# Half stacks, moved loads and a reordered tail in a fused attention and adapter kernel

**Trace summary.** One profiled execution on the slowest core, in us unless ns is written; L12 is line 12 of the kernel. 1 busy time (PEld: TensorE's weight loads), 2 busy tenths in 40 slices (PEclk: granted clock), 3 DMA queues, 4 the chain that ended last, 5 costly groups with the idle time before them and its releaser, 6 DMA issues.

```text
span 255.2 us, 5815 instructions
## 1 busy us (share of the span) xinstructions
PE 227.1 (89%) x1820; PEld 169.1 (66%) x1820; DVE 207.1 (81%) x902; ACT 187.5 (73%) x410; POOL 86.2 (34%) x116
## 2 busy tenths in 40 slices
PE   0599997979599799999999999999999989998991
PEld 0377665655377577777777867786778667866871
DVE  2577995998559999689688997799778997864996
ACT  2459876976368578987698779877987768678570
POOL 3507032731209803440326033503350530010672
PEclk9999999999689999999999999999999999999998
DMA  4996799977990489669944896489848910000004
GB/s 132 301 384 173 196 241 355 380 266 166 315 366 17 136 211 385 216 168 234 385 154 119 202 384 237 132 161 349 301 134 208 380 43 3 0 4 1 0 27 140
DMA packets 32354, 51.06 MB, mean 200 GB/s; under 512 B 2810, under 2 KB 14491, under 8 KB 31316
## 3 DMA queue, kind: packets, MB, share of 16 engines
q1 hardware_dynamic: 32036, 50.63, 63.6%
q10 hardware_dynamic: 288, 0.07, 0.2%
HBM read 45.41 MB, written 5.28 MB: 199 GB/s over the span
## 4 chain that ended last, share of the span: by engine, by line
PE 57%; DVE 20%; DMA 9%; issue 6%; ACT 2%; SPq 2%; POOL 1%; DVEq 0%; ACTq 0%; POOLq 0%
PE bank L992 17%; PE bank L1080 10%; PE bank L1046 7%; PE bank L1039 6%; DVE F L813 6%; PE bank L1135 5%; DMA F<-in_fside 4%; PE bank L1150 3%; DVE F L825 3%; DMA kparts_dram<-parts 3%; PE bank L1160 1%; DVE u L886 1%; PE bank L1114 1%; DMA kparts_dram<-parts_next 1%; PE bank L1012 1%
## 5 line engine op out<-in xcount | busy, mean ns | idle before, releaser
L813 DVE CUSTOM_DVE_ANT_0 F<-bank,F 128x256 f32<-128x256 f32 x256 | 96.6, 418 | 29.0 <-PE bank L1046 23.8
L550 ACT ACTIVATE PT<-bank 128x512 f32<-128x512 f32 x128 | 73.0, 589 | 18.9 <-PE bank L992 18.1
L992 PE MATMUL bank<-idf,F 128*128 128x128 f32 x512 | 77.8, 274 | 0.7 <-ACT PT L550 0.7
L560 ACT ACTIVATE F<-F,mx 128x256 f32<-128x256 f32 x128 | 57.8, 504 | 12.4 <-DVE mx L813 12.1
L992 PEld LDWEIGHTS bank<-idf,F 128*128 128x128 f32 x512 | 60.3, 141 | 4.5 <-issue 2.2
L1039 PE MATMUL bank<-maskb,idb 128*128 128x512 bf16 x96 | 37.5, 391 | 10.7 <-DVE mx L813 6.1
L825 DVE TENSOR_SCALAR F<-F,mx 128x256 f32<-128x256 f32 x128 | 47.0, 408 | 0.0
L1046 PE MATMUL bank<-kstack,qstack 72*128 72x256 bf16 x240 | 46.6, 275 | 0.0
L373 POOL TENSOR_TENSOR F<-F,maskb 128x512 f32<-128x512 f32 x32 | 37.7, 1188 | 4.8 <-DMA F<-in_fside 4.7
L381 POOL TENSOR_SCALAR rstd<-mv 128x2 f32<-128x2 f32 (+2 forms) x18 | 4.1, 228 | 100.1 <-DVE mv L871 84.7
L1080 PE MATMUL bank<-PT,vaug 128*32 128x256 f32 x512 | 34.5, 388 | 0.5 <-ACT PT L550 0.5
(11 more groups left out here) (137 smaller groups left out, 303.1 us busy)
## 6 DMA issues: line engine op xcount, KB each, us to landing
F<-in_fside SPq DMA_DIRECT2D x32, 1024.0 KB, 12.5
kstack<-kparts_dram SPq DMA_DIRECT2D x21, 192.0 KB
qstack<-qparts_dram SPq DMA_DIRECT2D x21, 192.0 KB
kparts_dram<-parts SPq DMA_DIRECT2D x7, 192.0 KB, 2.1
qparts_dram<-parts SPq DMA_DIRECT2D x7, 192.0 KB, 2.3
x_sb<-in_x SPq DMA_DIRECT2D x8, 128.0 KB, 9.3
kparts_dram<-parts SPq DMA_DIRECT2D x7, 128.0 KB, 2.1
out<-x_sb SPq DMA_DIRECT2D x3, 256.0 KB, 2.2
```

What stands on the lines that cost most here:

```text
L550: nc.scalar.activation(PT[:, k % NPT, :, :], ZB[k % 2][:, :].rearrange("p (t q) -> p t q", t=QT), ACT.Exp, scale=(-1.0 if center_engine(h) ...
L560: last = nc.scalar.activation(z, z, ACT.Identity, bias=mx[:, n % 2, t, place(h):place(h) + 1], scale=-1.0)
L813: last = nc.vector.tensor_tensor_reduce(out=F[:, r, h % G, t, :], in0=SB[h % 2][:, t * S:(t + 1) * S], in1=F[:, r, h % G, t, :], scale=1.0 ...
L992: return mm(dst, src, idf[:, :], start=start, stop=stop, is_transpose=True)
```

**Starting point.**

- median of 3 runs: 256.63 us (254.79 to 257.43)
- profiled execution, its own time: 256.96 us
- its span: 255.2 us
- TensorE busy (matmul): 227.1 us, 89%
- VectorE busy: 207.1 us, 81%
- ScalarE busy: 187.5 us, 73%
- GpSimd busy: 86.2 us, 34%
- main DMA queue: 50.63 MB, 63.6% of 16 engines' span
- shares of the chain that ended last: TensorE 57%, VectorE 20%, DMA 9%, issue 6%

**Computes.**

```python
scale, shift = split(silu(sin_emb(timestep)) @ W_ada + b_ada)
x = ln(src) * (1 + scale) + shift
q, k, v = heads(x @ Wq + bq), heads(x @ Wk + bk), heads(x @ Wv + bv)
scores = q @ k.T / sqrt(8) + attention_bias          # bias: (8, 16, 256, 256)
probs = softmax(where(mask, -inf, scores))
x = x + (merge(probs @ v) @ Wo + bo)
h = ln(x) * g2 + beta2
x = x + gelu2(h @ W1 + b1) @ W2 + b2                 # gelu2(a) = a * sigmoid(1.702 a)
hid = gelu(x @ down_W.T + down_b)                    # 32 wide
hid = where(valid, hid @ expert_W[d].T + expert_b[d], hid) + domain_emb[d]
out = ln(hid @ up_W.T + up_b + x) * gamma + beta
```

**Change tried.** It joins several edits.

- A stack (K or Q) is read back by two DMAs, one for heads 0 to 7 and one for heads 8 to 15, each with its own semaphore, and each as one transfer over overlapping windows instead of three transfers of 24 rows. The score stream waits for the half that it needs.
- The order of SyncE's queue: bias blocks 2 and 3 of the first batch go out around the parts and the stacks; for later batches the first bias block goes behind the stacks; the expert table is read early; x of batches 4 to 7 is read one at a time; the feed-forward weights, `down` and `up` are read in the third batch. The store and the reload of the picked expert weights move from ScalarE's queue to SyncE's.
- The expert picking (TensorE, VectorE) moves from steps 1 and 2 into step 0, and the one-hot preparation (`domains`, unchanged) ahead of the loop; the statistics of x of batches 4 to 7 are taken per batch; GpSimd fills `hid` with one memset instead of two.
- `ctxT_out` and `turn_ctxn` move from head 10 to head 11.
- In the tail: VectorE centres all of the last four heads, their transposed scores go to other banks, the feed-forward of batch 6 gets other banks for its first product and its bias by ScalarE, GELU is applied to several batches at once or straight from the bank, and the order of all streams is another. GpSimd's scaling of the first outputs waits until the last feed-forward product is formed on VectorE.

The core of the diff:

```diff
...
-        q_in = [sem(f"q_in{i}") for i in range(2)]
-        k_in = [sem(f"k_in{i}") for i in range(2)]
+        q_in = [[sem(f"q_in{i}_{half}") for half in range(2)] for i in range(2)]
+        k_in = [[sem(f"k_in{i}_{half}") for half in range(2)] for i in range(2)]
...
-        def center_engine(h):
-            return CENTER_ENGINE[h % len(CENTER_ENGINE)]
+        def center_engine(k):
+            return 'vec' if k >= B * H - G else CENTER_ENGINE[k % len(CENTER_ENGINE)]
...
-            period = len(CENTER_ENGINE)
...
-            each = CENTER_ENGINE.count(by)
-            return sm[by + "_centered"], k // period * each + CENTER_ENGINE[:k % period + 1].count(by)
+            return sm[by + "_centered"], sum(center_engine(i) == by for i in range(k + 1))
+        def turned_bank(k):
+            return (SB if H * B - G <= k < H * B - 2 else ZB)[k % 2]
+        def ff1_bank(c, j):
+            return (CB, SB[1])[j] if c == B - 2 else (MB, MC)[j]
...
+            def windows(src, b, step):
+                v = src[b % 2].rearrange("j d h s -> (j d) (h s)")
+                row = H * S
+                return bass.AP(tensor=v.tensor, offset=v.offset,
+                               ap=[[step * row, NPARTS], [row, NPARTS * HD], [1, row]])
+            def load_stack(dst, src, b, half, done):
+                h0, h1 = half * H // 2, (half + 1) * H // 2
+                sp.dma_start(dst[0:KROWS, b % 2, h0:h1, :].rearrange("p h s -> p (h s)"),
+                             src[:, :, h0 * S:h1 * S]).then_inc(done[b % 2][half], 16)
...
-            load_bias(0, 2)
-            load_bias(0, 3)
+            sp.dma_start(expert_sb, expert).then_inc(sm["expert_in"], 16)
...
-                    load_bias(b, 0)
...
+                if b == 0:
+                    load_bias(0, 2)
...
-                h0 = WHOLE if b == 0 else 0
+                first = WHOLE * 2 // H if b == 0 else 0
...
-                for i in range(NPARTS):
-                    sp.dma_start(kstack[i * NPARTS * HD:(i + 1) * NPARTS * HD, b % 2, h0:H, :]
-                                 .rearrange("p h s -> p (h s)"),
-                                 kparts_dram[b % 2, i:i + NPARTS].rearrange("j d h s -> (j d) (h s)")[:, h0 * S:H * S]
-                                 ).then_inc(k_in[b % 2], 16)
+                load_stack(kstack, windows(kparts_dram, b, HD), b, first, k_in)
...
-                for j in range(NPARTS):
-                    sp.dma_start(qstack[j * NPARTS * HD:(j + 1) * NPARTS * HD, b % 2, h0:H, :]
-                                 .rearrange("p h s -> p (h s)"),
-                                 qparts_dram[b % 2].rearrange("i d h s -> (i d) (h s)")[:, h0 * S:H * S]
-                                 ).then_inc(q_in[b % 2], 16)
-                if b == 1:
-                    load_bias(1, 0)
-                    load_x(3)
-                    sp.dma_start(expert_sb, expert).then_inc(sm["expert_in"], 16)
-                    sp.dma_start(up_sb[:, :], up).then_inc(sm["up_in"], 16)
+                load_stack(qstack, windows(qparts_dram, b, 0), b, first, q_in)
+                if first == 0:
+                    load_stack(kstack, windows(kparts_dram, b, HD), b, 1, k_in)
+                    load_stack(qstack, windows(qparts_dram, b, 0), b, 1, q_in)
+                load_bias(b, 0 if b else NG - 1)
+                if 1 <= b < B - 2:
+                    load_x(b + 2)
+                if b == 2:
+                    sp.dma_start(wts_sb[:, 6 * D:], wts[:, 6 * D:]).then_inc(sm["w2_in"], 16)
...
-                    for i in range(4, B):
-                        load_x(i)
-                    sp.dma_start(wts_sb[:, 6 * D:], wts[:, 6 * D:]).then_inc(sm["w2_in"], 16)
+                    sp.wait_ge(sm["wsel_ready"], 3)
+                    sp.dma_start(wsel_dram, wsel_rows).then_inc(sm["wsel_out"], 16)
+                if b == 2:
...
+                    sp.dma_start(up_sb[:, :], up).then_inc(sm["up_in"], 16)
+                    sp.wait_ge(sm["wsel_out"], 16)
+                    sp.wait_ge(sm["adapter_pads"], 4)
+                    sp.dma_start(wsel[0:A, :, :], wsel_dram.rearrange("b o a -> o b a")).then_inc(sm["wsel_in"], 16)
...
-                pool.wait_ge(sm["wsel_mm"], 2)
-                pool.memset(hid[:, :, :], 0.0).then_inc(sm["adapter_pads"], 1)
-                pool.wait_ge(sm["adapter_pads"], 5)
-                pool.memset(hid[A:A + 1, :, :], 1.0).then_inc(sm["adapter_pads"], 1)
-                pool.wait_ge(sm["adapter_pads"], 6)
+                pool.wait_ge(sm["wsel_mm"], 3)
+                pool.memset(hid[:, :, :], 1.0).then_inc(sm["adapter_pads"], 1)
...
-                     (2, 3): [(hid_pads, 1)], (2, 7): [(rstd1_out, 4 * QT, B * QT)]}
+                     (2, 3): [(hid_pads, 1)], }
+            for b in range(4, B):
+                drain[(b - 2, 9)] = [(rstd1_out, b * QT, (b + 1) * QT)]
...
+            pool.wait_ge(sm["g_ready"], 2 * B)
+            gamma_beta(0)
...
-            gamma_beta(0)
...
-                nc.scalar.activation(PT[:, k % NPT, :, :], ZB[k % 2][:, :].rearrange("p (t q) -> p t q", t=QT),
-                                     ACT.Exp, scale=(-1.0 if center_engine(h) == "act" else 1.0)
+                nc.scalar.activation(PT[:, k % NPT, :, :], turned_bank(k)[:, :].rearrange("p (t q) -> p t q", t=QT),
+                                     ACT.Exp, scale=(-1.0 if center_engine(k) == "act" else 1.0)
...
-            def gelu(b):
-                act.wait_ge(sm["hid_ready"], b + 1)
-                nc.scalar.activation(hid[0:A, b, :], hid[0:A, b, :], ACT.Gelu).then_inc(sm["ghid_ready"], 1)
-            def wsel_store(n):
-                act.wait_ge(sm["wsel_ready"], 3)
-                act.dma_start(wsel_dram, wsel_rows).then_inc(sm["wsel_out"], 16)
-            def wsel_load(n):
-                act.wait_ge(sm["wsel_out"], 16)
-                act.wait_ge(sm["adapter_pads"], 4)
-                act.dma_start(wsel[0:A, :, :], wsel_dram.rearrange("b o a -> o b a")).then_inc(sm["wsel_in"], 16)
+            def gelu(b0, b1):
+                act.wait_ge(sm["hid_ready"], b1)
+                nc.scalar.activation(hid[0:A, b0:b1, :], hid[0:A, b0:b1, :], ACT.Gelu
+                                     ).then_inc(sm["ghid_ready"], b1 - b0)
+            def hid_gelu(c):
+                act.wait_ge(sm["dn_done"], c + 1)
+                nc.scalar.activation(hid[0:A, c, :], ff_bank(c)[0:A, S:2 * S], ACT.Gelu, bias=col(DOWNB, 1, A)
+                                     ).then_inc(sm["ghid_ready"], 1)
+            def u_by_act(c, j):
+                act.wait_ge(sm["ff1_done"], 2 * c + j + 1)
+                act.wait_ge(sm["ff2_done"], c)
+                for i in range(2):
+                    f = 2 * j + i
+                    last = nc.scalar.activation(ff_tiles(c)[0][:, f, :], ff1_bank(c, j)[:, i * S:(i + 1) * S],
+                                                ACT.Identity, bias=col(B1 + f))
+                last.then_inc(sm["u_ready"], 1)
...
-                     5: [(residual_out, -1)], 9: [(mask_bias, -1)], 10: [(x3_out, 2), (ctxT_out, 1)],
+                     5: [(residual_out, -1)], 9: [(mask_bias, -1)], 10: [(x3_out, 2)], 11: [(ctxT_out, 1)],
...
-            drain = {(2, 3): [(wsel_store, 0)], (3, 3): [(wsel_load, 0)], (3, 15): [(adapter_out, 0), (adapter_out, 1)],
-                     (B, 3): [(hT_out, y2)],
-                     (B, 5): [(gelu, 0), (th_out, y2, 0), (gelu, 1), (ctxT_out, z), (th_out, y2, 1), (gelu, 2),
-                              (x2_out, z), (gelu, 3), (gelu, 4), (gelu, 5), (hT_out, z), (norm3_out, 0),
-                              (th_out, z, 0), (th_out, z, 1), (norm3_out, 1), (x3_out, y2), (x3_out, z),
-                              (hid_out, y2), (gelu, y2), (hid_out, z), (gelu, z)]}
+            drain = {(3, 15): [(adapter_out, 0), (adapter_out, 1)],
+                     (B, 3): [(gelu, 0, 1)],
+                     (B, 5): [(hT_out, y2), (gelu, 1, y2), (ctxT_out, z), (u_by_act, y2, 0), (x2_out, z),
+                              (th_out, y2, 0), (u_by_act, y2, 1), (th_out, y2, 1), (hT_out, z), (norm3_out, 0),
+                              (th_out, z, 0), (th_out, z, 1), (x3_out, y2), (norm3_out, 1), (x3_out, z),
+                              (hid_gelu, y2), (hid_gelu, z)]}
...
-            drain = {(0, 2): [(qk_part2, 1)], (0, 5): [(domains, 0)],
-                     (0, 9): [(stats1, 2 * QT, 3 * QT)], (1, 15): [(wsel_out, 0)],
-                     (2, 0): [(wsel_bias_out, 0)], (1, 3): [(stats1, 3 * QT, 4 * QT)], (1, 14): [(stats1, 4 * QT, 5 * QT)],
-                     (2, 1): [(halve_w2, 0)], (2, 3): [(stats1, 5 * QT, B * QT)],
-                     (B, 0): [(norm2, y2), (u_out, y2, 0), (norm_ctx, z), (u_out, y2, 1), (g_out, y2, 0),
-                              (g_out, y2, 1), (stats2, z), (norm3_stats, 0), (norm2, z), (norm3_stats, 1),
-                              (norm3_stats, 2), (u_out, z, 0), (u_out, z, 1), (g_out, z, 0), (g_out, z, 1),
```

(97 more changed lines are left out.)

**Estimate beforehand.** TensorE was taken to set the pace from the fourth batch on, leaving gains only in the first three batches and the tail: 256.63 - 6 - 1 - 1.5 = 248.1 us, between 243.0 and 254.0.

**Effect.** Change in run time: +34.4%.

| | before | after |
|---|---|---|
| median of 4 runs | 256.73 us (254.79 to 257.43) | 345.91 us (342.49 to 348.11) |
| ratio after / before | | 1.344, 95% interval 1.333 to 1.356 |
| span of the profiled execution | 255.2 us | 340.7 us |

In some executions of a kernel the granted clock was lower and the time up to 1.7% longer; the ratios and their intervals use the other executions alone.

A forecast was written before the change was run, and what follows sets the result against it.

The forecast's parts named there:

- the first half of the heads would wait less: Third batch's first score, where TensorE stands 2.84 us for whole K and Q stacks: half the bytes needed; no separate size.
- its 6 us of gain: Stretch 48.50 to 83.30 us, one batch, 9.40 us over the regular one: 6 us counted as saved.
- 1 us of gain for the bias blocks: Bias block waited for 11.28 us from 30.50 us on, competing with stacks and loads that now move: 1 us saved.
- the new place of the first bias block: Third batch's stretch: stores of the parts no longer stand behind a 1 MB bias block; no separate size.
- The way to a slower end that it named: Early third batch: VectorE's halving waits for weights behind a bias block, experts lengthen first batch; about 260 us, slower 0.07.
- the several causes that the prediction gave for it: Third batch's stretch: parts' stores freed, half the bytes, experts moved out, statistics cut up, one GpSimd fill less; 6 us together.
- the regular batches would stay as they are: From the fourth batch on: TensorE busy 25.26 of 25.40 us, none of that work removed, so no gain.
- The 1.5 us of gain in the tail: Tail, TensorE's waits of 0.53 and 0.60 us on ScalarE: own banks, VectorE's centring, new ScalarE order save 1.5 us.

**Why the prediction was wrong.**

The main cause of the outcome is the new form of the stacks' reads. One read now covers three overlapping windows of 24 rows, and its outermost dimension is 3. Such a read kept 3.0 rows in flight on average, with 0.20 of the 16 DMA engines busy where nothing else moved, and the stacks of a batch took 18.8 to 20.1 us in place of 6.7 to 8.3. With the two outer dimensions exchanged and nothing else, 8 to 11 were in flight and the kernel took 255.19 us in place of 345.91; the windowed read alone, put into the kernel before, took it from 256.86 to 350.48 us (one run). The Trainium skill, page "DMA: Bandwidth & Descriptors", section "🔬 Why a DMA increments its semaphore by 16 and not by 1", says that a read issued from SyncE is split over the largest number of engines, at most 16, that divides the outermost size on both sides. By that rule it is 3 for sizes 3 and 72 (the rows of a stack in SBUF), and 12 for 24 and 24 or 24 and 72; the trace agrees with 3.0 in flight, 9.9 to 11.5, and 8.1 to 10.9.

Point by point:

- The step that failed: the prediction took it that the first half of the heads would wait less because it needs half of the bytes, counted this among the causes of its 6 us of gain, and put the new form of the read at nothing. It counted bytes and never the engines that move them. Measured, the first half of Q landed 11.14 us after its issue, behind the first half of K; all the stacks of a batch had taken 6.7 to 8.3 us before.
- It allowed 1 us of gain for the bias blocks, which go through the same queue. Behind the slow reads the first block of a batch landed some 21 us after its issue, and VectorE waited 80.9 us for such blocks where it had waited 2.8. This is nearly all of the 85 us of span.
- It counted the new place of the first bias block, behind the stacks, as a gain. With slow stacks it is a loss: with that block alone put back ahead of them the kernel took 321.38 us (one run), 21 to 27 us less than the changed kernel. With the exchanged dimensions VectorE waited only 1.9 us for a bias block and 2.1 us without a named cause; no run put the block ahead of fast stacks.
- The way to a slower end that it named, VectorE's halving of the feed-forward weights waiting for their load, has no row in the waits of the changed kernel. Such a wait came up, with 8.9 us, where the bias block went ahead of the slow stacks again.
- The 6 us expected in the stretch of the third batch were right in size: with the exchanged dimensions the stretch around it fell from 59.71 to 52.68 us, by 7.03, and its granted clock rose from 0.94 to 1.00. Fast stacks are needed for it. No run took the several causes that the prediction gave for it apart, so that the size fits may be luck.
- That the regular batches would stay as they are was wrong. The statistics, cut up by batch, put GpSimd's root between its two mask additions; the second one then falls on VectorE's centring, which takes 1.52 us and not 0.61. With that root moved behind the additions as well, the three batches that had grown each lost 0.73 to 0.76 us, and the kernel took 252.59 us where the exchange alone had taken 255.19 (measured on two chips; the kernel before took 256.77 and 256.86 us there).
- The 1.5 us of gain in the tail, from more banks, VectorE's centring and another order, were wrong too: the tail takes 45.51 us with the exchanged dimensions and took 43.57. The start loses 1.14 us; VectorE now waits there 2.8 us for the table of domains, issued behind a bias block. These two are read from the traces alone, and no run took them apart, so their causes stay open.

So with the exchanged dimensions the 7.03 us gained are given back as 1.14 at the start, 0.90 + 0.87 + 0.86 - 0.48 = 2.15 in the regular batches, and 1.94 in the tail; 1.80 us are left, 253.4 against 255.2 us of span. This sum is of one execution of each kernel. The runs of the kernel before lie between 253.41 and 257.83 us, and the ratio of 0.999 (0.994 to 1.004) does not show the 1.80 us as a gain.

**What to carry to other kernels.**

Price a rewritten DMA by its outermost dimension before its bytes: fewer, larger transfers lose if their outermost size is a small number such as 3, and exchanging two dimensions can repair it. A slow read in a shared queue can be paid by what stands behind it, so look for the wait one load further on as well, and at the DMA row of the page for stretches where few engines are busy. When small work on GpSimd is moved, see which VectorE instruction it now pushes its larger neighbours onto.

**What the runs showed of the hardware.**

- A bias block behind reads that kept 3 engines busy was not held up as a whole. It was issued at 114.76 us, and the busy share stayed at 0.20 to 0.32 until 118 us; then the other engines were filled (0.99 to 1.04 up to 122 us), and 416 of its 512 rows had begun by 122.3 us. It was complete only at 135.6 us, 3.5 us after the last row of the stacks.
- SyncE's own issue of a small x load, behind the stacks and one bias block, took 5.81 to 6.36 us in four batches. In a fifth it took 0.50 us, and the issue of the next three bias blocks took 16.08 us. With the exchanged dimensions no x load took over 0.52 us, and three bias blocks took 4.65 and 5.02 us in two batches.
- A row of 4 KB took 0.20 us on average with 3 in flight (0.17 to 0.19 us before the bias block's first row, with the other engines idle), and 0.23 to 0.25 us with 8 to 11 in flight. So a row was only a little faster for having the other engines idle.
- The wait costs twice. TensorE stood from 126.9 to 136.5 us, and the granted clock went from 1.00 to 0.50 (1.2 GHz of 2.4) near 130 us. It stayed there until 140 us, though TensorE worked again from 136.5 us on: a mask product of L1065 took 0.61 us at 136.52 and 0.38 us at 124.87. Over the kernel TensorE's busy time rose from 227.1 to 243.8 us for the same 1820 matmuls.
- VectorE's centring of a head, 128x256 fp32 twice from and to SBUF, took 0.61 us alone and 1.52 us where a GpSimd addition of 1.28 us overlapped it.
